# Gate stage: strided transposes in place, w_out centred, residual and norm in one VectorE operation

### What is the reference?

```python
def attn(x, w_in, b_in, w_a, b_a, w_b, b_b, w_out, b_out):
    z = jnp.einsum('bth,eh->bet', x, w_in) + b_in[None, :, None]
    ca = causal_dw_conv(z[:, :h, :], w_a, b_a)      # 64 taps, one filter a channel
    cb = causal_dw_conv(z[:, h:, :], w_b, b_b)
    cat = jnp.concatenate([ca * sigmoid(cb), cb * sigmoid(ca)], axis=1)
    return jnp.einsum('bet,he->bth', cat, w_out) + b_out[None, None, :]

x = x + layernorm(attn(layernorm(x), ...))          # layernorm: (y - mean) / sqrt(var + 1e-5)
h = layernorm(x)
logits = silu(h @ router_w1) @ router_w2            # 16 experts, top 64 of 512 tokens each
x = x + layernorm(experts(h, logits, w1, w2, w3))
```

### What was edited?

The transposes read `zw` directly, 64 elements between neighbours, and the slab copies are gone. `woutT` and `b_out` have their mean over the output channels subtracted, once, on VectorE in the middle of the convolution; y then has mean zero. VectorE computes y * rstd + x in two operations per group, which replace ScalarE's norm of y, GpSimd's `nmr` of y and GpSimd's add. The residual and the moments of x1 are taken in the same step, so the pipeline has one step fewer. The steps are written out in full rather than looped. The first expert's weights are requested after the last transposes instead of after the last slab copy.

```diff
-LAST_STAGE = 7
-STEADY = (LAST_STAGE, NS - 1)
+LAST_STAGE = 6
...
-def _pipeline(eng, step):
-    for n in range(STEADY[0]):
-        step(n, n % 2)
-    _pairs(eng, *STEADY, step)
-    for n in range(STEADY[1], NS + LAST_STAGE):
+def _pipeline(step):
+    for n in range(NS + LAST_STAGE):
         step(n, n % 2)
...
-        sp.wait_ge(slab_ready, NS)
+        sp.wait_ge(gT_ready, DB * NS)
         load_weights(0, 0)
...
# GpSimd
-        def add_residual(u, s):
-            pool.wait_ge(yn_ready, u + 1)
-            pool.wait_ge(xres_loaded[s], _landed(u, s))
-            pool.tensor_tensor(x_region[:, bass.ds(u * (ST * D), ST * D)], xres[s],
-                               ybuf[s].rearrange("p i d -> p (i d)"), ALU.add).then_inc(x1_ready, 1)
...
-                scalars(0, 1 - s, ST, n - 3, y_stats, y_rstd, y_nmr)
...
-                scalars(1, s, ST, n - 4, x1_stats, x1_rstd, x1_nmr)
-            if _on(n, 3):
-                add_residual(n - 3, 1 - s)
+                scalars(1, 1 - s, ST, n - 3, x1_stats, x1_rstd, x1_nmr)
+            if _on(n, 2):
+                if later(n, 4):
+                    _hold(pool, x1_ready, n - 3, pool_passed)
+                scalars(0, s, ST, n - 2, y_stats, y_rstd)
...
# TensorE
         def turn_gate(u, s):
-            pe.wait_ge(slab_ready, u + 1)
...
-                    op = pe.transpose(ps[:, 2 * s + k, j * P:(j + 1) * P], slab[s][:, j, k * P:(k + 1) * P], ident[:, :])
+                    op = pe.transpose(ps[:, 2 * s + k, j * P:(j + 1) * P], zw[:, k * P:(k + 1) * P, u * SB + j:u * SB + j + 1].rearrange("p c o -> p (c o)"), ident[:, :])
...
# ScalarE: norm_y is gone; norm_h moves from n - 4 to n - 3, keep_hT and router_sigmoid one step up too
-        def norm_y(u, s):
-            act.wait_ge(y_nmr, u + 1)
-            for i in range(ST):
-                op = act.activation(ybuf[s][:, i, :], ybuf[s][:, i, :], ACT.Identity, bias=nmr[0][s][:, i:i + 1],
-                                    scale=rstd[0][s][:, i:i + 1])
-            op.then_inc(yn_ready, 1)
...
# VectorE
-        _rounds(dve, 0, NCH, HRING, conv_out)
+        def centre_wout():
+            dve.wait_ge(wout_out, 1)
+            dve.tensor_reduce(wout_sum[:, :], woutT[:, :, :], AXIS.X, ALU.add)
+            dve.tensor_reduce(bout_sum[:, :], bout_sb[:, :], AXIS.X, ALU.add).then_inc(wout_sum_ready, 1)
...
+            for c in range(CB):
+                dve.tensor_scalar(woutT[:, c, :], woutT[:, c, :], wout_sum[:, c:c + 1], None, ALU.add).then_inc(wout_centred, 1)
+        dve.wait_ge(small_in, 16 * 5)
+        _rounds(dve, 0, NCH // 2, HRING, conv_out)
+        centre_wout()
+        _rounds(dve, NCH // 2, NCH, HRING, conv_out)
...
-        def take_slab(u, s):
-
-            if later(u, 2):
-                dve.wait_ge(gT_ready, DB * (u - 1))
-            src = zw[:, 0:D, bass.ds(u * SB, SB)].rearrange("p c j -> p j c")
-            dve.tensor_copy(slab[s], src).then_inc(slab_ready, 1)
...
+        def add_residual(u, s):
+            dve.wait_ge(y_rstd, u + 1)
+            dve.wait_ge(xres_loaded[s], _landed(u, s))
+            for i in range(ST):
+                op = dve.scalar_tensor_tensor(x_region[:, bass.ds(u * (ST * D) + i * D, D)], ybuf[s][:, i, :], rstd[0][s][:, i:i + 1],
+                                              xres[s][:, i * D:(i + 1) * D], ALU.mult, ALU.add)
+            op.then_inc(x1_ready, 1)
...
         def gate_step(n, s):
 
-            if _on(n, 4):
-                partial_x1(n - 4, s)
-            if _on(n, 6):
-                activate_router(n - 6)
-            if _on(n, 4):
-                moments(ST, 1, s, n - 4, x1_bn, x1_stats)
+            if _on(n, 3):
+                add_residual(n - 3, 1 - s)
+                partial_x1(n - 3, 1 - s)
+            if _on(n, 5):
+                activate_router(n - 5)
+            if _on(n, 3):
+                moments(ST, 1, 1 - s, n - 3, x1_bn, x1_stats)
             if _on(n, 1):
                 gates(n - 1, 1 - s, 0)
-            if _on(n, 4):
-                terms(ST, 1, s, n - 4, x1_stats)
+            if _on(n, 3):
+                terms(ST, 1, 1 - s, n - 3, x1_stats)
             if _on(n, 1):
                 gates(n - 1, 1 - s, 1)
-            if _on(n, 7):
-                keep_logits(n - 7, 1 - s)
-            if _on(n, -1):
-                take_slab(n + 1, 1 - s)
+            if _on(n, 6):
+                keep_logits(n - 6, s)
             if _on(n, 2):
                 bias_y(n - 2, s)
...
-        take_slab(0, 0)
```

More of the change, by code:

```diff
@@ L9 @@
 ALU = mybir.AluOpType
+AXIS = mybir.AxisListType
 ACT = mybir.ActivationFunctionType
@@ L111, in sandwich_kernel @@
     bout_sb = sb("bout_sb", [P, D])
+    wout_sum = sb("wout_sum", [P, CB])
+    bout_sum = sb("bout_sum", [P, 1])
     bab_sb = sb("bab_sb", [P, DB, 2])
@@ L163, in sandwich_kernel @@
     pick = late(2 * T + 6 * CAP)
-    slab = [late(SB * D).rearrange("p (j c) -> p j c", c=D) for _ in range(2)]
     gated = [late(CB * STOK).rearrange("p (c t) -> p c t", t=STOK) for _ in range(2)]
@@ L236, in sandwich_kernel @@
     conv_ready = sem("conv_ready"); conv_out_v = sem("conv_out_v"); conv_out_a = sem("conv_out_a")
-    slab_ready = sem("slab_ready"); gT_ready = sem("gT_ready"); sig_ready = sem("sig_ready")
+    wout_sum_ready = sem("wout_sum_ready"); wout_centred = sem("wout_centred"); gT_ready = sem("gT_ready"); sig_ready = sem("sig_ready")
     gate_ready = sem("gate_ready")
@@ L440, in gate_step @@
                 if later(n, 5):
-                    _hold(pool, yn_ready, n - 4, pool_passed)
-                scalars(0, 1 - s, ST, n - 3, y_stats, y_rstd, y_nmr)
-            if _on(n, 4):
-                if later(n, 6):
-                    _hold(pool, h_ready, n - 5, pool_passed)
-                scalars(1, s, ST, n - 4, x1_stats, x1_rstd, x1_nmr)
-            if _on(n, 3):
-                add_residual(n - 3, 1 - s)
+                    _hold(pool, h_ready, n - 4, pool_passed)
+                scalars(1, 1 - s, ST, n - 3, x1_stats, x1_rstd, x1_nmr)
[3 more added lines that the diff above has]
+                scalars(0, s, ST, n - 2, y_stats, y_rstd)
         pool.wait_ge(conv_ready, 2 * NCH)
-        _pipeline(pool, gate_step)
+        _pipeline(gate_step)
         for e in range(2):
@@ L674, in gate_step @@
                 turn_gate(n - 1, 1 - s)
-            if _on(n, 6):
-                route1(n - 6)
+            if _on(n, 5):
+                route1(n - 5)
             if _on(n, 2):
                 project_out(n - 2, s, 0)
-            if _on(n, 5):
-                turn_h(n - 5, 1 - s)
+            if _on(n, 4):
+                turn_h(n - 4, s)
             if _on(n, 2):
                 project_out(n - 2, s, 1)
-            if _on(n, 6):
-                route2(n - 6)
+            if _on(n, 5):
+                route2(n - 5)
         pe.wait_ge(small_in, 16 * 5)
-        _pipeline(pe, gate_step)
+        pe.wait_ge(wout_centred, CB)
+        _pipeline(gate_step)
         pe.wait_ge(logit_out, NS)
@@ L868, in gate_step @@
                 sigmoids(n - 1, 1 - s)
-            if _on(n, 6):
-                router_sigmoid(n - 6)
+            if _on(n, 5):
+                router_sigmoid(n - 5)
+            if _on(n, 4):
+                keep_hT(n - 4)
             if _on(n, 3):
-                norm_y(n - 3, 1 - s)
-            if _on(n, 5):
-                keep_hT(n - 5)
-            if _on(n, 4):
-                norm_h(n - 4, s)
+                norm_h(n - 3, 1 - s)
         act.wait_ge(small_in, 16 * 5)
-        _pipeline(act, gate_step)
+        _pipeline(gate_step)
         def round_w12(e, s, w, hi, raw):
@@ L1064, in conv_out @@
             dve.tensor_copy(zw_t[:, bass.ds(q * (PAIRS * W), PAIRS // 2 * W)], ps[:, 2 * s, :]).then_inc(conv_out_v, 1)
-        _rounds(dve, 0, NCH, HRING, conv_out)
+        def centre_wout():
+            dve.wait_ge(wout_out, 1)
+            dve.tensor_reduce(wout_sum[:, :], woutT[:, :, :], AXIS.X, ALU.add)
+            dve.tensor_reduce(bout_sum[:, :], bout_sb[:, :], AXIS.X, ALU.add).then_inc(wout_sum_ready, 1)
+            dve.wait_ge(wout_sum_ready, 1)
+            dve.tensor_scalar(wout_sum[:, :], wout_sum[:, :], -1.0 / D, None, ALU.mult)
+            dve.tensor_scalar(bout_sum[:, :], bout_sum[:, :], -1.0 / D, None, ALU.mult).then_inc(wout_sum_ready, 1)
+            dve.wait_ge(wout_sum_ready, 2)
+            dve.tensor_scalar(bout_sb[:, :], bout_sb[:, :], bout_sum[:, 0:1], None, ALU.add).then_inc(wout_sum_ready, 1)
+            for c in range(CB):
[4 more added lines that the diff above has]
+        _rounds(dve, NCH // 2, NCH, HRING, conv_out)
         def branch(s, k, a):
             return ps[:, 2 * s + k, :].rearrange("p (j a t) -> p j a t", a=2, t=BLK)[:, :, a, ::-1]
-        def take_slab(u, s):
-            if later(u, 2):
-                dve.wait_ge(gT_ready, DB * (u - 1))
-            src = zw[:, 0:D, bass.ds(u * SB, SB)].rearrange("p c j -> p j c")
-            dve.tensor_copy(slab[s], src).then_inc(slab_ready, 1)
```

(2 more changed lines are left out.)

### What does the profiler show before the change?

One profiled execution on the slowest core, in us unless ns is written; L12 is line 12 of the kernel. 1 busy time (PEld: TensorE's weight loads), 2 busy tenths in 40 slices (PEclk: granted clock), 3 DMA queues, 4 the chain that ended last, 5 costly groups with the idle time before them and its releaser, 6 DMA issues.

```text
span 620.1 us, 11145 instructions
## 1 busy us (share of the span) xinstructions
PE 510.6 (82%) x3550; PEld 448.0 (72%) x3550; DVE 365.4 (59%) x788; ACT 336.1 (54%) x542; POOL 308.7 (50%) x310
## 2 busy tenths in 40 slices
PE   3978749998898999722999999999999999999300
PEld 3766639997787888520788898888888888889300
DVE  4787632125998888575475555556665555554284
ACT  2799991113475667541365555555655565554164
POOL 5423700000466655453507666666676666634577
PEclk9988978998999999965799999999999999999755
DMA  7325225762043334721536555566766556623686
GB/s 223 83 68 169 70 65 184 228 205 69 19 152 103 101 121 133 247 76 36 166 137 161 130 117 136 154 161 161 169 165 148 124 114 151 160 25 36 139 260 203
DMA packets 64109, 83.24 MB, mean 134 GB/s; under 512 B 9296, under 2 KB 51152, under 8 KB 63056
## 3 DMA queue, kind: packets, MB, share of 16 engines
q1 hardware_dynamic: 51120, 65.30, 33.5%
q0 software_dynamic: 12288, 16.79, 15.5%
q10 hardware_dynamic: 672, 0.79, 0.5%
HBM read 60.43 MB, written 21.36 MB: 132 GB/s over the span
## 4 chain that ended last, share of the span: by engine, by line
PE 62%; DVE 15%; issue 7%; ACT 6%; POOL 5%; DMA 2%; ACTq 1%; DVEq 1%; POOLq 0%
PE ps L549 46%; PE ps L613 9%; PE ps L715 2%; PE ps L641 2%; ACT zw L835 2%; DVE bn L993 2%; DVE zw L1076 1%; DVE zw L1083 1%; POOL nmr L413 1%; ACT zw L797 1%; POOL rstd L410 1%; DVE zw L1028 1%; ACT zw L795 1%; DMA ffn_sum<-yrow,rowT 1%; DVE fin_bn L1260 1%
## 5 line engine op out<-in xcount | busy, mean ns | idle before, releaser
L1224 DVE TENSOR_TENSOR hid<-ps,silu 128x512 f32<-128x512 f32 x64 | 44.3, 691 | 115.4 <-PE ps L549 102.6
L410 POOL TENSOR_TENSOR rstd<-vare,mhalf 128x2 f32<-128x2 f32 (+1 forms) x40 | 30.5, 763 | 156.9 <-DVE vare L1007 156.9
L549 PE MATMUL ps<-rT_hi,w_hi 128*128 128x512 f32 x256 | 101.1, 395 | 1.4 <-DVE rT_lo L1214 1.4
L488 POOL DMA_INDIRECT ffn_sum<-yrow,sidx x48 | 77.6, 1617 | 47.2 <-ACT yrow L937 39.9
L549 PE MATMUL ps<-rT_lo,w_hi 128*128 128x512 f32 x256 | 100.7, 393 | 0.0
L549 PE MATMUL ps<-rT_hi,w_lo 128*128 128x512 f32 x256 | 100.5, 392 | 0.0
L549 PE MATMUL ps<-w_hi,hid_hi 128*128 128x256 f32 x256 | 73.6, 288 | 0.0
L549 PE MATMUL ps<-w_lo,hid_hi 128*128 128x256 f32 x256 | 72.5, 283 | 0.0
L549 PE MATMUL ps<-w_hi,hid_lo 128*128 128x256 f32 x256 | 72.5, 283 | 0.0
L923 ACT ACTIVATE silu<-ps 128x512 f32<-128x512 f32 x64 | 38.3, 598 | 55.2 <-PE ps L549 55.2
L480 POOL DMA_INDIRECT stage<-ffn_tokens,gidx x48 | 53.2, 1108 | 21.7 <-issue 11.0
(11 more groups left out here) (128 smaller groups left out, 1070.8 us busy)
## 6 DMA issues: line engine op xcount, KB each, us to landing
stage<-in_L_ffn_w SPq DMA_DIRECT2D x48, 512.0 KB, 5.0
x_region<-hankel_rows SPq DMA_DIRECT2D x16, 512.0 KB, 4.2
x_region<-in_L_attn_x SPq DMA_DIRECT2D x8, 512.0 KB, 3.8
x_region<-hankel_rows SPq DMA_DIRECT2D x32, 128.0 KB, 4.2
zw<-in_L_attn_x SPq DMA_DIRECT2D x16, 256.0 KB, 2.9
ffn_sum<-zeros SPq DMA_DIRECT2D x16, 256.0 KB, 2.6
ffn_tokens<-zw SPq DMA_DIRECT2D x16, 256.0 KB, 2.2
stage<-ffn_sum SPq DMA_DIRECT2D x8, 512.0 KB, 5.2
```

Of the source, the lines that this page charges most:

```text
L410: pool.tensor_tensor(rstd[k][s][:, 0:n], vare[k][s][:, 0:n], mhalf[:, 0:n], ALU.pow).then_inc(rstd_done, 1)
L488: pool.indirect_dma_start(out=acc_dram, out_offset=bass.IndirectOffsetOnAxis(ap=numbers[:, k:k + 1], axis=0), in_=yrow[s][:, k, :], in_off ...
L549: op = pe.matmul(o, a, m, start=n == 0, stop=n == len(todo) - 1)
L1224: dve.tensor_tensor(hid[f % 2][:, :], ps[:, 3 + 2 * (f % 2), :], silu[f % 2][:, :], ALU.mult).then_inc(hid_ready, 1)
```

### What were the times without the change?

| quantity | value |
|---|---|
| median time / range | 623.89 us / 622.71 to 624.36 us |
| profiled execution's span | 620.1 us |
| busy over the span: PE, DVE, ACT, POOL | 82%, 59%, 54%, 50% |
| last convolution result written (ACT L820 ends) | 148.28 us |
| first slab copy starts / first transposes (PE L632) | 148.31 / 149.76 us |
| last logits copied (DVE L1111 starts) | 267.31 us |
| gates (DVE L1083) of groups 1, 3, 4 start | 154.18, 165.44, 171.48 us |
| DVE slab copy L1076 in 147.5 to 268 us | 16 copies, 21.3 us |
| ACT norm of y, L841 | 32 operations, 17.5 us |
| POOL residual add L434 | 16 operations, 20.6 us |
| GB/s over the span | 134 |

### Did it help?

The kernel needs nearly the same time, 0.49% more.

The changed kernel takes 626.35 us (median of 5 runs, 625.80 to 626.84) against 622.77 us for the kernel before (5 runs, 621.83 to 624.36). The ratio is 1.0049, with a 95% interval of 1.0033 to 1.0065: 3.6 us slower by the medians. The profiled execution spans 624.4 us, against 620.1.

What follows compares the result with a forecast made beforehand. VectorE was taken to set the gate stage's pace. Slower filling (3.5 us) and full steps (1 us), less an earlier start (1.4 us) and shorter tail (0.7 us), gave +2.4 us and 626.3 us, between 619 and 631.

Steps and rivals of the forecast that it cites:

- VectorE sets the pace: Gate stage: VectorE, busy 24.4 of 27 us over four steady steps, was taken to set the pace; TensorE 25.1.
- wait about 0.9 us for rstd: Opening of each gate-stage step: VectorE stands for about 0.9 us until GpSimd's rstd, from VectorE's last variance, is ready.
- The residual costs about 0.9 us: VectorE, each group: two added operations cost about 0.8 us, and the following moments wait about 0.1 more.
- A steady step of 7.0 us against 6.95: Gate stage: bias and moments 2.24, wait 0.9, residual 0.9, rest 2.97, about 7.0 us against 6.95 before.
- The pipeline fills more slowly: Filling steps: about 6 us apart before, 6.6 to 7.0 after, about 3.5 us more over four steps.
- First transposes 1.4 us sooner: Start of the gate stage: the first transposes start 1.4 us sooner.
- The tail 0.7 us shorter: Tail: removing ScalarE's norm and GpSimd's add shortens only the tail, saving 0.7 us.
- The centring costs nothing: Convolution: nothing added for the centring, which falls into idle time there.
- Some ten full steps add 1 us: Full gate-stage steps after filling: some ten of them add 1 us in all.
- I add nothing for the strided transposes: Gate stage: strided transposes add nothing, since TensorE has 0.7 us of slack per step.
- the other side of the forecast: Written-out steps lose issue gaps, wait shrinks, TensorE paces: 0.5 us off twelve steps, 618 us; faster by over 0.3%: 0.27.
- TensorE's own pace: Gate stage: TensorE's own 6.3 us a step would become the pace if VectorE's wait shrinks.

### Why the prediction came out right, and which of its steps missed

The main cause of the measured slowdown is the place of the residual. In the changed kernel VectorE opens each step with the residual, whose scale rstd GpSimd computes from the variance that VectorE finished last. VectorE stands still for 0.81 us per group, 13.0 us over 16 groups, and then does 0.91 us of work that in a full step two other engines did before without holding it up. That uses up what the rest of the change gave. With only the steps written out, a full step of the kernel before takes 6.56 us. The wait and the residual add 1.72, the missing slab copy takes off 1.25, and a wait of 0.23 us for ScalarE goes, which makes 6.80, the shorter of the changed kernel's two alternating steps. So the full steps stay at 6.87 us on average, as before the change, and the loss lies in the steps that had been shorter: the four while the pipeline fills (+3.50 us in the profiles) and the last three, which had no slab copy to lose (+2.15). One full step slowed by TensorE's clock adds another 1.6, and an earlier start of the stage gives 1.8 back.

The runs show both halves. The in-place transposes with written-out steps, without the rest, take 614.01 us, 9.3 us under the kernel before; adding the centring and the residual on VectorE makes it 626.35 us. With the residual left on GpSimd, VectorE waits 1.19 us for TensorE in each step of 6.35 us, and this idle time takes in most of the added 1.72 us: 0.5 us a step is left. Where the slab copies stay and VectorE has no such idle time, the same addition takes a step from 6.56 to 8.04 us and the kernel from 619.17 to 641.78. With the residual scaled by a ready constant, so that only the wait is gone, the changed kernel takes 616.42 us, 9.9 us less. With one half of the gates moved ahead of the residual, which fills the wait with work and leaves nothing out, it takes 620.36 us, 6.0 us less. TensorE's clock has a part in these differences, since it fell at different places in the profiled executions: about 1.6 us of the 9.9 and of the 6.0 is one step that was slow at half clock. The way to the last bias is free of the falls in the tail (all in us, from the profiles):

| kernel | last convolution result to last bias | from there to last logits | clock at 0.50 in the tail from |
|---|---|---|---|
| before | 104.92 | 14.11 | 267 |
| before, steps written out | 102.20 | 17.55 | 255 |
| before, written out, transposes in place | 96.43 | 15.77 | 253 |
| changed | 110.44 | 13.74 | 265 |
| changed, residual scaled by a constant | 100.59 | 12.82 | 255 |
| changed, half of the gates first | 103.56 | 14.70 | 256 |
| changed, transposes of contiguous data | 109.29 | 14.69 | 260 |
| changed, slab copies kept | 124.66 | 13.74 | 280 |

Point by point, against the forecast of 626.3 us (the measured median is 626.35):

- VectorE sets the pace, and the new order makes it wait about 0.9 us for rstd: right in kind, and 0.81 us in the trace.
- The residual costs about 0.9 us with the wait for its own result: it is 0.91.
- A steady step of 7.0 us against 6.95: the steps are 6.80 and 6.93 in turn, 6.87 on average, against the same 6.87 before. The forecast said nearly no change, and there is none.
- The pipeline fills more slowly, 3.5 us over four steps: 26.95 us instead of 23.45, so +3.50.
- First transposes 1.4 us sooner: from the last convolution result to the first transposes it was 1.48 us and is 0.09. Up to the first bias 1.78 us are won. In the kernel before TensorE's clock was at 0.50 from 151 to 154 us, and in the changed kernel it held 1.00 there.
- The tail 0.7 us shorter: it is 0.37 shorter, and not for the forecast's reason alone. From the variance of the last y to the moments of its x1 it was 3.81 us and is 1.73. From the last bias to these moments 2.09 us are won, and 1.72 are lost again behind them, where TensorE runs at half clock from 265 us on.
- The centring costs nothing, since it falls into idle time of the convolution: no cost shows, as the convolution ends at 147.10 to 148.06 us in the five kernels with the centring and at 146.98 to 148.28 in the three without.
- "Some ten full steps add 1 us" missed. Its own 7.0 against 6.95 makes 0.06 us a step, 0.6 over ten. In the profile eight full steps add 1.65 us, and one of them accounts for it: a step of 8.49 us, 1.6 to 1.7 us too long, in which TensorE's granted clock fell to 0.50 after TensorE had stood still for 1.57 us.
- The last steps before the end of the gates have no term in the forecast. They had no slab copy in the kernel before, so nothing was taken from them, and they still got the wait and the residual: they were 5.54, 6.60 and 5.21 us and became 6.92, 6.81 and 5.77, together +2.15.
- "I add nothing for the strided transposes" is nearly right in the time, and its reason was too generous. TensorE's slack was not 0.7 us a step after the change but 0.5 (6.87 against the 6.35 us that it needs with strided transposes): its weight loads went from 150 to 257 ns, eight transposes from about 0.9 to 1.22 us, and every second step VectorE waits about 0.1 us for TensorE. With contiguous reads the time is 625.51 us, 0.8 us less, within the intervals. The Trainium skill, Advanced Engine Details and Errata, SBUF Cachelines, states a penalty when each access falls on another 16-byte line. The elements here lie 256 bytes apart, and the trace agrees, with 257 ns against 150.
- The writing out of the steps was given a part only on the other side of the forecast. By itself it takes 3.7 us off the kernel before (619.17 us; the steady step falls from 6.87 to 6.56 us). The sum had no term of its own for it, though the new step was added up without the gap of 0.49 us that the old one has. Part of what the in-place transposes seem to win is this.
- TensorE's own pace was put at 6.3 us without the cost of the stride. With written-out steps and strided transposes but the norm and the residual left on ScalarE and GpSimd, TensorE never pauses and a step takes 6.35 us. The opposite case (the wait shrinks) came at 616 us when the residual was scaled by a constant, near the 618 that was named.

So the mechanism is shown, and the closeness of the total is partly luck. In the profiles the gate stage, from the last convolution result to the last logits, takes 119.03 us before and 124.18 after, +5.15 where the sum had +2.4: it left out +2.15 of the last steps and 0.65 of the 1.65 of the full steps, the start won 0.4 more and the tail 0.3 less. The profiles as a whole differ by +4.3 us, because the convolution happened to end 0.8 us earlier, and the timed medians differ by +3.6. And the sum was added to 623.89 us, the median of three runs; over five the kernel before takes 622.77. The forecast of the time missed by 0.05 us, that of the difference by 1.2.

### What carries over to other kernels?

When work moves to the engine that sets the pace, look at what its first operation there reads: if another engine makes it from the last thing this engine did, the round trip is now idle time in every step, here 0.81 us for a power of 0.70 us. Merging two operations on idle engines into one on the full engine saves nothing, and it ends up beside whatever the rest of the change saves. Try the halves of a change apart, since here one half won 9 us and the other lost 12. Put independent work between the producer and the consumer of a small value: the order alone changed the time by 6.0 us, of which some 1.6 are a step that the half clock had slowed.

### What did the runs show of the hardware?

Transposes that read float32 elements 256 bytes apart load their weights in 257 ns instead of 150. In the kernel before, GpSimd's tiny product `nmr` of x1 took 1.12 to 1.24 us where it met VectorE's slab copy, though it is two elements per partition; the one of y, which meets no copy, took 0.20. After the change the product of x1 takes 0.20 too. It before and after, in turn:

```profile
220.86 1.32 DVE L1076 COPY zw<-zw 128x1024 f32 x1
221.03 1.23 POOL L413 TENSOR_TENSOR nmr<-negm,rstd 128x2 f32<-128x2 f32 x1 [0.18 <-POOL rstd L410]
```

```profile
217.89 0.19 POOL L411 TENSOR_TENSOR nmr<-negm,rstd 128x2 f32<-128x2 f32 x1 [0.18 <-POOL rstd L408]
```

In the first it ends (222.26) just after the copy (222.18). The Trainium skill, SBUF — State Buffer, "SBUF: two separate sides", says that GpSimd and some of VectorE's operations hold one pair of ports exclusively, for a whole instruction. The trace agrees. In the kernel with in-place transposes and no slab copies, which keeps both products, all 32 take 0.19 to 0.22 us, and in the changed kernel with the slab copies kept the product of x1 meets the copy again, and it takes 1.23 us in the median.

The looped steps of the gate stage were 0.3 us longer each than the written-out ones, 6.87 against 6.56 us. A loop of two steps shows one gap of 0.49 us on VectorE in which it waits for nothing that the profile shows, and its wait for ScalarE's output in the router is 0.41 us in one of the two steps and absent in the other, against 0.23 in each when written out. Where the rest comes from was not tried.

The granted clock of TensorE fell to 0.50 in the middle of the gate stage near 163 and 183 us in the changed kernel, near 182 in the one with contiguous reads, and four times between 167 and 248 us in the one that keeps the slab copies, where each full step is 8.03 to 8.06 us nonetheless, since VectorE sets the pace. In the changed kernel the falls came after 1.83 and 1.57 us without a matmul, in the one with contiguous reads after 2.06. With the residual scaled by a constant, and with the gates ahead of the residual, the clock stayed at 1.00 from 174 to 250 us. An idle time of this length does not settle it. In the tail TensorE stands still for 2.16 us both in the kernel before and in the one with only the steps written out. In the first the clock held 1.00 for ten microseconds more, in the second it fell about a microsecond after the next matmul. The tail then took 14.11 against 17.55 us, as much as whole changes are worth here. Whether the falls come at the same places in each execution was not looked at.
